# Eighteen small matmuls ahead of a convolution's first weights, and a last strip stored unit by unit

**Profiler page.** One profiled execution on the slowest core, in us unless ns is written; L12 is line 12 of the kernel. 1 busy time (PEld: TensorE's weight loads), 2 busy tenths in 40 slices (PEclk: granted clock), 3 DMA queues, 4 the chain that ended last, 5 costly groups with the idle time before them and its releaser, 6 DMA issues.

```text
span 344.4 us, 6758 instructions; the slowest of 8 cores (341.6 to 344.4 us)
## 1 busy us (share of the span) xinstructions
PE 300.0 (87%) x2670; PEld 246.9 (72%) x2670; DVE 208.4 (60%) x406; ACT 165.5 (48%) x194; POOL 138.4 (40%) x85
## 2 busy tenths in 40 slices
PE   0020799999999889999999999999999999999990
PEld 0020355555988768878988888999888888888870
DVE  2657989999578365475468788423543543443371
ACT  1017975393876451850862945749376061050020
POOL 3005052638735433597435661575533714000000
PEclk9999999999999999999999999999999999999998
DMA  7997994899527785599699999594058553443446
GB/s 165 260 288 129 205 193 81 149 220 225 72 58 198 187 160 146 151 205 226 185 203 182 263 199 239 146 181 61 2 138 208 138 135 96 116 129 103 116 114 183
DMA packets 42271, 55.58 MB, mean 161 GB/s; under 512 B 4352, under 2 KB 40192, under 8 KB 42240
## 3 DMA queue, kind: packets, MB, share of 16 engines
q1 hardware_dynamic: 41344, 54.09, 70.8%
q10 hardware_dynamic: 896, 1.06, 1.2%
HBM read 36.26 MB, written 18.87 MB: 160 GB/s over the span
## 4 chain that ended last, share of the span: by engine, by line
PE 84%; DMA 4%; DVE 4%; issue 3%; SPq 2%; POOL 1%; ACT 0%; DVEq 0%; ACTq 0%
PE conv L1127 51%; PE fus L1199 18%; PE conv L1153 12%; DMA wf<-in_wbase 4%; PE fus L1153 2%; DVE w_lo L820 1%; SPq L334 1%; DVE xr L932 1%; DVE a_stats L761 1%; POOL wf L558 1%; SPq L356 0%; PE conv L1199 0%; DVE y L910 0%; ACT w_hi L581 0%; SPq L430 0%
## 5 line engine op out<-in xcount | busy, mean ns | idle before, releaser
L1127 PE MATMUL conv<-z_hi,w_lo 128*128 128x192 f16 (+1 forms) x720 | 177.9, 247 | 0.0
L1127 PE MATMUL conv<-z_lo,w_hi 128*128 128x192 f16 (+1 forms) x720 | 177.9, 247 | 0.0
L1127 PE MATMUL conv<-z_hi,w_hi 128*128 128x192 f16 (+1 forms) x720 | 177.8, 247 | 0.0
L645 ACT ACTIVATE xr<-y 32x384 f32<-32x384 f32 x92 | 50.6, 549 | 111.5 <-DVE y L910 101.0
L1127 PEld LDWEIGHTS conv<-z_lo,w_hi 128*128 128x128 f16 x720 | 70.3, 98 | 12.4 <-issue 12.4
L1127 PEld LDWEIGHTS conv<-z_hi,w_hi 128*128 128x128 f16 x720 | 70.5, 98 | 7.4
L932 DVE SCALAR_TENSOR_TENSOR xr<-fus,bias,rest 128x384 f32<-128x384 f32 x94 | 56.7, 613 | 30.2 <-PE fus L1199 29.5
L1199 PE MATMUL fus<-xr,wx 128*128 128x384 f32 x188 | 72.1, 496 | 1.8 <-DVE xr L932 1.8
L1127 PEld LDWEIGHTS conv<-z_hi,w_lo 128*128 128x128 f16 x720 | 70.3, 98 | 0.0
L594 ACT ACTIVATE z_f<-z_f,shf,scl 64x2112 f32<-64x2112 f32 (+2 forms) x30 | 50.7, 1704 | 2.1 <-DVE shf L796 1.5
L768 DVE BATCH_NORM_STATS2 x_stats<-xr 96x6 f32<-96x512 f32 x72 | 43.6, 673 | 0.0
(11 more groups left out here) (119 smaller groups left out, 248.5 us busy)
## 6 DMA issues: line engine op xcount, KB each, us to landing
xr<-in_x SPq DMA_DIRECT2D x60, 288.0 KB, 7.7
out<-xr SPq DMA_DIRECT2D x48, 288.0 KB, 3.6
rest<-in_x SPq DMA_DIRECT2D x48, 96.0 KB, 2.8
out<-xr SPq DMA_DIRECT2D x48, 96.0 KB, 3.6
z_f<-in_x SPq DMA_DIRECT2D x32, 132.0 KB, 7.5
xr<-in_x SPq DMA_DIRECT2D x6, 384.0 KB, 11.1
att_in<-in_x SPq DMA_DIRECT2D x6, 384.0 KB, 9.2
xr<-in_wbase SPq DMA_DIRECT2D x1, 1024.0 KB, 16.7
```

Of the source, the lines that this page charges most:

```text
L645: last = nc.scalar.activation(dst, src, ACT.Copy)
L1127: ins = nc.tensor.matmul(dst[:, :, n0:n1], w, z[:, par, j, e, p:p + NR, n0 + m:n1 + m], start=(first and i == 0 and n == 0), stop=(last an ...
```

**Starting point.**

- time, median of 3: 345.28 us
- the profiled execution's own time: 346.21 us
- its span on the slowest core: 344.4 us (8 cores: 341.6 to 344.4)
- TensorE busy: 300.0 us, 87%
- VectorE, ScalarE, GpSimd busy: 60%, 48%, 40%
- first convolution matmul: 36.31 us
- end of TensorE's last matmul: 336.45 us
- data moved in the last two of 40 slices: 114 and 183 GB/s
- chain that ended last: PE 84%, DMA 4%, DVE 4%, issue 3%

**Task.**

```python
# x: (16, 64, 192, 192) float32
def _gn(v, G=32, eps=1e-5):        # group norm: 2 channels per group, no affine part
    ...
def _forward(x, w1, b1, w2, b2, lk_filter, fusion_w, fusion_b):
    F_att, F_idt = (x[:, :ATT], x[:, ATT:])              # ATT = 16
    pooled = F_att.mean(axis=(2, 3))
    h1 = jax.nn.gelu(pooled @ w1.T + b1, approximate=False)
    k = (h1 @ w2.T + b2).reshape(B, ATT, SK, SK)         # 3x3 kernels of each image
    ...                                                  # out_dk: depthwise 3x3 with k
    out_lk = lax.conv_general_dilated(F_att, lk_filter, ...)   # dense 13x13, 16 -> 16
    out = jnp.concatenate([out_lk + out_dk, F_idt], axis=1)
    out = jnp.einsum('bchw,oc->bohw', out, fusion_w) + fusion_b[None, :, None, None]
    return out
x = x + _forward(_gn(x), ...)
```

**Modification.**

`WARM` = 18 matmuls follow the hidden-layer product on TensorE. They multiply constants that are already loaded (128 x 128, float32) into a PSUM bank that nobody reads before it is written anew. The last strip is stored by 16 DMAs in place of 8: for each unit, SyncE's queue stores the 48 channels of both row pairs (96 partitions), ScalarE's queue the 16 others (32 partitions), each once that unit is evacuated. The size of the contiguous pieces in memory stays the same. The final waits count accordingly.

```diff
+WARM = 18
...
+        last_stored = sem("last_stored")
...
+        def store_unit(eng, n, part, ch):
+
+            eng.wait_ge(out_ready, NQ * (S - 1) + n + 1)
+            u = unit_at(S - 1, n)
+            image, tile = divmod(TPS * (S - 1) + u // TA, TILES)
+            at = HALF * (u % TA)
+            eng.dma_start(out_v[image, :, ch, TA * tile + u % TA, :],
+                          xr[part, load_of(TILES * image + tile) % R, at:at + HALF]).then_inc(last_stored, 16)
+
...
-            last_tiles = range(TPS * (S - 1), TPS * S)
-            for i in last_tiles:
-                sp.wait_ge(out_ready, units_until(i))
-                for part, k, ch in idt_parts + att_parts:
-                    store_part(sp, i, part, k, ch)
+            for n in range(NQ):
+                store_unit(sp, n, slice(0, XIDT), slice(ATT, C))
 
             for k in range(STORES):
-                sp.wait_ge(x_stored[k], 64 * (B * TILES // STORES))
+                sp.wait_ge(x_stored[k], 64 * len(range(k, TPS * (S - 1), STORES)))
+            sp.wait_ge(last_stored, 2 * 16 * NQ)
...
             place(S - 1, 1)
+            for n in range(NQ):
+                store_unit(act, n, slice(XIDT, 128), slice(0, ATT))
...
             hidden_of(0)
+            for n in range(WARM):
+                nc.tensor.matmul(fus[:, 1, 0:128], c("ag"), c("ones"), start=True, stop=True)
 
             pe.wait_ge(z_ready, 1)
```

**Effect.** The kernel now needs 7.0% more time.

The changed kernel takes 370.77 us (median of 4 runs) against 345.35 us for the kernel before (median of 4). The ratio is 1.0696, with a 95% interval from 1.0593 to 1.0798: slower by 7%. It leaves out one run of the changed kernel, which took 412.96 us with a lower granted clock (0.83 to 0.89) on one die. The profiled execution took 370.24 us, with spans of 365.0 to 368.4 us on the eight cores. Its trace, on the slowest core (core 0), answers to the three groups of rows as follows. The lines of the kernel text have moved by 11 (L1153 is L1164 now), and brackets hold the pause before an instruction and what ended it.

A forecast was written before the change was run, and what follows sets the result against it. TensorE was taken as the bound from first weights to last unit, with what comes before and after added. 345.28 - 0.5 (start) - 3.4 (end) = 341.4 us, 8 times in 10 between 339.8 and 343.2 us.

The forecast's parts named there:

- the three groups of rows: Profile rows the forecast cited: TensorE's first convolution matmuls; strip 2's group product with VectorE's aggregate; the last strip's evacuations and stores.
- The strongest way to the other side: Start and last stores: TensorE stalls, at half pace for 5 us twice, sixteen smaller stores land no sooner: about 347 us.
- the 3.4 us forecast: Last strip's stores: units leave when ready on two queues, so the span ends at 341.0 us: 3.4 us saved.
- The sum allowed 0.6 us of issue: Behind the last evacuation: 337.1 + 0.6 for the issue + 2.7 = 340.4 us at best.
- 2.5 us to be at stake: Convolution's start: some sixteen matmuls at half pace until about 41.3 us cost about 16 x 0.16 = 2.5 us.
- the 0.5 us: Convolution's start: the part of the 2.5 us kept, since strip 2's group product has almost no slack behind VectorE.
- the limit that the forecast did have: Strip 2's group product: VectorE's aggregate ends at 90.09 us, TensorE starts the product at 90.16 us, almost no slack.

**Why the prediction was wrong.**

The forecast was 341.4 us, within 339.8 to 343.2 us, and the kernel took 370.77 us.

**The main cause.** Each new store of the last strip covers both row pairs of a unit, so its description of the output in memory has the 2 row pairs as the outermost dimension, where the old stores had 48 or 16 channels. With that shape the strip's 1.57 MB move at 50 GB/s and a DMA share of 0.13, in place of about 240 GB/s and 0.91, and the span ends 31.1 us after the last evacuation in place of 7.3 us. With each store split into one per row pair, and all else of the change kept, the kernel took 344.83 us (346.06 us for the kernel before beside it); with this shape alone, put into the kernel before, it took 373.0 us; with 4 groups outermost in place of 2, it took 355.24 us at 99 GB/s and a share of 0.27.

Read as numbers of busy engines, the shares of 0.13 and 0.27 come close to 2/16 and 4/16 (0.125 and 0.25). That 2 or 4 groups outermost leave a store to 2 or 4 of the 16 DMA engines is my estimate from these shares; no trace here shows single engines, nor why the outermost size should set their number. What the trace does show is that both queues together moved no more than one alone, 50 GB/s.

**The step that failed** was the sentence that the 1.57 MB, begun at 333.4 us, move at the 240 GB/s of the old tail and would be through by 340.0 us. That rate was read from stores with 48 or 16 channels outermost. The contiguous pieces do keep their size (1536 bytes), but what the change altered was the outermost dimension, and with it the rate fell to 50 GB/s. The strongest way to the other side was sought in stalls of TensorE and in small stores that land no sooner; it gave 347 us, so it missed this too.

**The rest of the end.** The forecast took the stores to start about 3 us earlier, and they do; the last evacuation is about where it was (337.29 us, before 337.09 us). Once the stores move at the higher rate (196 GB/s at a share of 0.69), this pays, but less than the 3.4 us forecast: the kernel with each store split by row pair is 344.83 - 347.27 = -2.4 us from the kernel with the extra matmuls alone, and the tail behind the last evacuation is 5.4 us in place of 7.5 us. The sum allowed 0.6 us of issue behind the last evacuation. In the split kernel each queue takes 0.47 us per store (7.46 us for 16, some waits in it), and issuing ends at 338.8 us, 3.3 us behind the last evacuation. That split kernel has twice the stores that the forecast counted; what the intended number would give at that rate was not run.

**The start.** I expected the 18 extra matmuls to bring TensorE to full pace, 2.5 us to be at stake and 0.5 us to be kept. That little could be kept was right; the 0.5 us were not there. With the extra matmuls alone the kernel took 347.27 us, 1.0025 (1.0003 to 1.0047) of the kernel before. On one of the eight cores full pace held over the pause of about 3 us behind them. On the other seven the convolution ran at half pace again, on five from its first matmul and on two behind four and six matmuls of 0.33 us, on one of the five after a pause of the same length and with the granted clock at 0.50. Where full pace held, the time saved met the limit that the forecast did have: strip 2's group product, a small product that needs VectorE's aggregate at about 88 us, and for which TensorE then waited 0.84 us. From the convolution's start to that product 0.2 us was saved on average.

A second term was missing in the forecast. VectorE waits for the load of the residual at about 160 us, 2.4 us on average where it waited 0.7 us before, and from that group product to the last evacuation the cores took 0.8 us longer on average, longest where that wait was longest (248.6 us with 3.33 us, 247.0 us with 1.46 us). This is not the saved time being taken back: the core that started earliest waited least. Whether the extra matmuls make the load late stays open, since the same wait came to 1.6 us on average in a kernel without them that differs from the kernel before only in its last stores.

**What to carry to other kernels.**

When a store is regrouped, write down the outermost dimension of its view of memory, not only bytes and contiguous pieces: here merging two stores over a dimension of 2 cost 370.77 - 344.83 = 25.9 us, far more than the issue that it was to save (7.36 us for all 16 of SyncE's stores when they are split). The sign in these profiles is a flat DMA share with work queued, 0.13 with 2 groups outermost and 0.27 with 4, and its shadow is a queue whose issues suddenly take 3 us each (24.67 us for 8). Before TensorE is given work ahead of its start, look at the waits downstream for what isn't ready earlier. And before two runs are compared, see that the two programs differ: a description of memory that is only named differently can be built into the same instruction.

**What the runs showed that I had not expected.**

A second queue added no rate here: with both active the core moved 50 GB/s at a share of 0.13, and 50 GB/s with one alone. Naming 48 channels as 2 x 24 or 4 x 12 changed nothing (344.44 and 344.02 us), because the instructions come out the same, while 4 groups that can't be joined took 355.24 us. ScalarE's 8 stores of 48 KB were issued in 7.63 us while SyncE's 8 of 144 KB took 24.67 us. With the extra matmuls alone, half pace returned after a pause of 3.01 us on one core and not after 3.09 us on another. VectorE's wait for the residual's load at about 160 us cost nothing while it was short: in the kernel before, waits of up to 1.28 us left the stretch from the group product to the last evacuation at 246.9 to 247.0 us, and one of 2.40 us made it 247.7 us. And a mean granted clock of 0.956 was no throttling of the work: the clock reads 1.00 over 39 to 337 us and 0.50 in the idle tail behind it.
